# Gated delta rule on one core: keys scaled by the root of beta, another order of evictions and key products

### Which function is being tuned?

```python
# B x T = 2 x 1024 tokens of 128 features, H = 8 heads, K = V = 128
q = l2norm(silu(n @ Wq));  k = l2norm(silu(n @ Wk));  v = silu(n @ Wv)
beta = sigmoid(n @ Wb);    alpha = sigmoid(n @ Wa)
l2norm(x) = x * rsqrt(sum(x * x) + 1e-06)

def step(S, (q_t, k_t, v_t, a_t, b_t)):
    kS = einsum('bhk,bhkv->bhv', k_t, S)
    bk = b_t * k_t
    S = a_t * (S - bk * kS) + bk * v_t
    o = einsum('bhk,bhkv->bhv', q_t, S)
x = x + o.reshape(b, t, H * V) @ Wo
```

### What was edited?

The keys are scaled by the root of beta over their norm: the inverse root is now taken of (sum of squares + 1e-6) times (1 + exp(-z)), so the keys carry the root of beta on both sides of their products. Kb, its turning and its eviction are gone. The values are scaled by the same root, which comes from the same power on GpSimd, in place of beta from a reciprocal on VectorE. VectorE writes X64 before Bv and Kd, which move behind the first evictions of the key products. TensorE computes the decay exponents where it turned Kb, half of the key products before the level-64 product and half after it. ScalarE takes the exponentials before the off-diagonal blocks. GpSimd takes both powers first, and multiplies the log decays (laU) only after P16 is written.

```diff
@@ -233,15 +233,15 @@
 
     raw = {n: sb("raw" + n, [P, H, P]) for n in "qkv"}
     sq = sb("sq", [P, 2, H, P])
-    ss = sb("ss", [P, 2, H]); sse = sb("sse", [P, 2, H]); rn = sb("rn", [P, 2, H])
-    Q = sb("Q", [P, H, P]); K = sb("K", [P, H, P]); Kb = sb("Kb", [P, H, P]); Qg = sb("Qg", [P, H, P])
+    ss = sb("ss", [P, 2, H]); sse = sb("sse", [P, 3, H]); rn = sb("rn", [P, 3, H])
+    Q = sb("Q", [P, H, P]); K = sb("K", [P, H, P]); Qg = sb("Qg", [P, H, P])
     Kd = sb("Kd", [P, 2, H, P]); Bv = sb("Bv", [P, 2, H, P])
     z = sb("z", [P, 16]); zneg = sb("zneg", [P, 16]); ez = sb("ez", [P, 16]); lz = sb("lz", [P, 8])
-    zmin = sb("zmin", [P, 8]); eb = sb("eb", [P, 8]); beta = sb("beta", [P, 2, 8]); la = sb("la", [P, 2, 8])
+    zmin = sb("zmin", [P, 8]); la = sb("la", [P, 2, 8])
     laU = sb("laU", [P, H, P])
     G = sb("G", [P, 3, 3, 8])
-    bG = sb("bG", [P, 2, 8])
-    kT = sb("kT", [P, 2, H, P]); kbT = sb("kbT", [P, H, P]); qT = sb("qT", [P, H, P]); qGT = sb("qGT", [P, 2, H, P])
+    nG = sb("nG", [P, 2, 8])
+    kT = sb("kT", [P, 2, H, P]); qT = sb("qT", [P, H, P]); qGT = sb("qGT", [P, 2, H, P])
     E = sb("E", [P, H, P])
     AT = sb("AT", [P, 2, H, P]); PT = sb("PT", [P, 2, H, P]); XT = sb("XT", [P, 2, H, P])
     Ab = sb("Ab", [P, H, SB, SB]); prod = solve_views(sb("prod", [P, H * SB * (SB + 1) // 2]))
@@ -255,10 +255,10 @@
     blocks8 = nc.dram_tensor("gdn_blocks", (2, P // SB, H, SB, SB), F32).ap()
 
     s = {n: c.sem("gdn_" + n) for n in (
-        "ba", "z", "ez_in", "ez", "lz", "zb", "beta", "la", "laU", "proj_q", "proj_k", "proj_v",
+        "ba", "z", "ez_in", "ez", "lz", "zb", "la", "laU", "proj_q", "proj_k", "proj_v",
         "raw_q", "raw_k", "raw_v", "sq_k", "sq_q", "ss_k", "ss_q", "sse_k", "sse_q", "rn_k", "rn_q",
-        "K", "Q", "Kb", "Kd", "Bv", "Qg", "lst", "G", "bG",
-        "tk", "tb", "tq", "tg", "kT", "kbT", "qT", "qGT", "d", "E", "kk", "AT", "kq", "PT",
+        "K", "Q", "Kd", "Bv", "Qg", "lst", "G", "nG",
+        "tk", "tq", "tg", "kT", "qT", "qGT", "d", "E", "kk", "AT", "kq", "PT",
         "put", "got", "ones", "sub", "XTs", "Xc", "a8", "P8", "b8", "u8", "X16", "a16", "P16", "b16", "u16", "X32", "XTd", "X64d", "a32", "P32", "b32",
         "X64", "XTo", "a64", "P64", "b64", "XT",
         "ks", "R", "u", "U", "ot", "oT", "ku", "S", "wo", "y")}
@@ -317,18 +317,17 @@
         wait(e, "laU", n + 1)
         e.wait_ge(s["ones"], SB + 5)
         for p in range(2):
-            wait(e, "kbT", 2 * n + p + 1)
+            wait(e, "kT", 2 * n + p + 1)
             e.matmul(ps[:, 3 + p, :], c.gt, laU[:, half[p], :].rearrange("p h n -> p (h n)"), start=True, stop=False)
             e.matmul(ps[:, 3 + p, :], identb[:, :], never[:, :].unsqueeze(1).broadcast_to([P, HG, P]), start=False, stop=True)\
                 .then_inc(s["d"], 1)
 
-    def pe_kk(e, n):
-        for p in range(2):
-            wait(e, "E", 2 * n + p + 1)
-            for h in range(HG * p, HG * p + HG):
-                ins = e.matmul(ps[:, 3 + p, (h % HG) * P:(h % HG + 1) * P], kT[:, n % 2, h, :], kbT[:, h, :],
-                               start=True, stop=True)
-            ins.then_inc(s["kk"], 1)
+    def pe_kk(e, n, p):
+        wait(e, "E", 2 * n + p + 1)
+        for h in range(HG * p, HG * p + HG):
+            ins = e.matmul(ps[:, 3 + p, (h % HG) * P:(h % HG + 1) * P], kT[:, n % 2, h, :], kT[:, n % 2, h, :],
+                           start=True, stop=True)
+        ins.then_inc(s["kk"], 1)
 
     def pe_kq(e, n):
         for p in range(2):
@@ -495,15 +494,15 @@
         if inv is not None:
             pe_a32(e, inv)
         if new is not None:
-            pe_turn(e, new, Kb, "Kb", "tb", "kT", 2 * new + 1)
+            pe_decay(e, new)
         if inv is not None:
             pe_b32(e, inv)
         if new is not None:
-            pe_decay(e, new)
+            pe_kk(e, new, 0)
         if inv is not None:
             pe_a64(e, inv)
         if new is not None:
-            pe_kk(e, new)
+            pe_kk(e, new, 1)
         if inv is not None:
             pe_b64(e, inv)
         if new is not None:
@@ -606,12 +605,9 @@
             act_silu(e, "v", new)
             act_decay_total(e, new)
             act_take(e, new, kT[:, new % 2], "tk", "kT")
-            act_take(e, new, kbT, "tb", "kbT")
+            act_decay(e, new)
         if inv is not None:
             act_off32(e, inv)
-        if new is not None:
-            act_decay(e, new)
-        if inv is not None:
             act_p64(e, inv)
             act_off64(e, inv)
         if new is not None:
@@ -620,13 +616,13 @@
             act_take(e, new, qGT[:, new % 2], "tg", "qGT")
 
     def dve_r(e, n):
-        wait(e, "bG", n + 1)
+        wait(e, "nG", n + 1)
         wait(e, "Bv", n + 1)
         for p in range(2):
             wait(e, "ks", 2 * n + p + 1)
             wait(e, "u", 2 * (n - 1) + p + 1)
             for h in range(HG * p, HG * p + HG):
-                ins = e.scalar_tensor_tensor(R[:, h, :], ps[:, p, (h % HG) * P:(h % HG + 1) * P], bG[:, n % 2, h:h + 1],
+                ins = e.scalar_tensor_tensor(R[:, h, :], ps[:, p, (h % HG) * P:(h % HG + 1) * P], nG[:, n % 2, h:h + 1],
                                              Bv[:, n % 2, h, :], ALU.mult, ALU.add)
             ins.then_inc(s["R"], 1)
 
@@ -640,9 +636,8 @@
 
     def dve_decay(e, n):
         wait(e, "ez", n + 1)
-        e.tensor_scalar(eb[:, :], ez[:, 0:8], 1.0, None, ALU.add).then_inc(s["zb"], 1)
-        wait(e, "zb", n + 1)
-        e.reciprocal(beta[:, n % 2, :], eb[:, :]).then_inc(s["beta"], 1)
+        wait(e, "rn_k", n)
+        e.tensor_scalar(sse[:, 1, :], ez[:, 0:8], 1.0, None, ALU.add).then_inc(s["zb"], 1)
         wait(e, "lz", n + 1)
         e.tensor_tensor(la[:, n % 2, :], zmin[:, :], lz[:, :], ALU.subtract).then_inc(s["la"], 1)
 
@@ -651,33 +646,36 @@
         wait(e, "sq_" + kind, n + 1)
         e.tensor_reduce(ss[:, j, :], sq[:, j], AX, ALU.add).then_inc(s["ss_" + kind], 1)
         wait(e, "ss_" + kind, n + 1)
-        e.tensor_scalar(sse[:, j, :], ss[:, j, :], 1e-6, None, ALU.add).then_inc(s["sse_" + kind], 1)
+        if kind == "k":
+            wait(e, "zb", n + 1)
+            e.scalar_tensor_tensor(sse[:, 0, :], ss[:, 0, :], 1e-6, sse[:, 1, :], ALU.add, ALU.mult)\
+                .then_inc(s["sse_k"], 1)
+        else:
+            e.tensor_scalar(sse[:, 2, :], ss[:, 1, :], 1e-6, None, ALU.add).then_inc(s["sse_q"], 1)
 
     def dve_k(e, n):
         wait(e, "rn_k", n + 1)
         wait(e, "tk", 2 * n)
         e.tensor_tensor(K[:, :, :], raw["k"][:, :, :], wide(rn[:, 0, :]), ALU.mult).then_inc(s["K"], 1)
-        wait(e, "K", n + 1)
-        wait(e, "beta", n + 1)
-        wait(e, "tb", 2 * n)
-        e.tensor_tensor(Kb[:, :, :], K[:, :, :], wide(beta[:, n % 2, :]), ALU.mult).then_inc(s["Kb"], 1)
 
     def dve_q(e, n):
         wait(e, "rn_q", n + 1)
         wait(e, "tq", 2 * n)
         wait(e, "Qg", n)
-        e.tensor_tensor(Q[:, :, :], raw["q"][:, :, :], wide(rn[:, 1, :]), ALU.mult).then_inc(s["Q"], 1)
+        e.tensor_tensor(Q[:, :, :], raw["q"][:, :, :], wide(rn[:, 2, :]), ALU.mult).then_inc(s["Q"], 1)
 
     def dve_values(e, n):
 
         wait(e, "raw_v", 2 * n + 2)
         wait(e, "R", 2 * n - 2)
-        e.tensor_tensor(Bv[:, n % 2], raw["v"][:, :, :], wide(beta[:, n % 2, :]), ALU.mult).then_inc(s["Bv"], 1)
+        e.tensor_tensor(Bv[:, n % 2], raw["v"][:, :, :], wide(rn[:, 1, :]), ALU.mult).then_inc(s["Bv"], 1)
         wait(e, "G", n + 1)
-        e.scalar_tensor_tensor(bG[:, n % 2, :], G[:, n % 3, 0, :], -1.0, beta[:, n % 2, :], ALU.mult, ALU.mult)\
-            .then_inc(s["bG"], 1)
         wait(e, "ku", 2 * n - 2)
         e.tensor_tensor(Kd[:, n % 2], K[:, :, :], wide(G[:, n % 3, 1, :]), ALU.mult).then_inc(s["Kd"], 1)
+
+    def dve_gain(e, n):
+        wait(e, "G", n + 1)
+        e.tensor_scalar(nG[:, n % 2, :], G[:, n % 3, 0, :], -1.0, None, ALU.mult).then_inc(s["nG"], 1)
 
     def dve_at(e, n):
         for p in range(2):
@@ -791,24 +789,31 @@
         if inv is not None:
             dve_p32(e, inv)
         if new is not None:
-            dve_values(e, new)
+            dve_gain(e, new)
         if inv is not None:
             dve_x64(e, inv)
         if new is not None:
             dve_at(e, new)
+            dve_values(e, new)
             dve_pt(e, new)
 
     def pool_round(e, n):
         inv, new = n + 1 if 0 <= n + 1 < NUN else None, n + 2 if n + 2 < NUN else None
         if new is not None:
+            wait(e, "sse_k", new + 1)
+            wait(e, "K", new)
+            wait(e, "Bv", new)
+            e.tensor_tensor(rn[:, 0:2, :].rearrange("p a h -> p (a h)"), sse[:, 0:2, :].rearrange("p a h -> p (a h)"),
+                            c.neg_half[:, 0:2 * H], ALU.pow).then_inc(s["rn_k"], 1)
+            wait(e, "sse_q", new + 1)
+            wait(e, "Q", new)
+            e.tensor_tensor(rn[:, 2, :], sse[:, 2, :], c.neg_half[:, 0:H], ALU.pow).then_inc(s["rn_q"], 1)
```

(6 more changed lines are left out.)

### What does the profiler show before the change?

One profiled execution on the slowest core, in us unless ns is written; L12 is line 12 of the kernel. 1 busy time (PEld: TensorE's weight loads), 2 busy tenths in 40 slices (PEclk: granted clock), 3 DMA queues, 4 the chain that ended last, 5 costly groups with the idle time before them and its releaser, 6 DMA issues. The chain is left out here.

```text
span 2621.7 us, 42558 instructions
## 1 busy us (share of the span) xinstructions
PE 2168.6 (83%) x15729; PEld 1348.0 (51%) x15729; DVE 1833.5 (70%) x4454; ACT 1188.6 (45%) x1968; POOL 507.4 (19%) x399
## 2 busy tenths in 40 slices
PE   4898988989689997989996888888882678888756
PEld 2677777777654443544444666666661421111334
DVE  5766767667465456465557777777779989999678
ACT  3454544545145443144442333333330269999612
POOL 2322323223120001100002444434341000000220
PEclk9898989989889998789998999999995889999978
DMA  1000000000006542044441000000000040000000
GB/s 62 7 11 7 11 11 7 11 7 11 23 12 153 128 118 62 1 106 126 121 109 26 21 20 20 20 20 20 17 3 0 5 161 33 33 17 17 19 1 16
DMA packets 75350, 102.82 MB, mean 39 GB/s; under 512 B 27835, under 2 KB 54259, under 8 KB 69235
## 3 DMA queue, kind: packets, MB, share of 16 engines
q1 hardware_dynamic: 65971, 100.35, 14.3%
q10 hardware_dynamic: 9216, 0.27, 0.2%
HBM read 90.10 MB, written 10.49 MB: 38 GB/s over the span
## 5 line engine op out<-in xcount | busy, mean ns | idle before, releaser
L2307 DVE TENSOR_REDUCE qc_mx<-ps 128x1 f32<-128x1024 f32 x256 | 298.9, 1217 | 17.9 <-PE ps L2323 17.8
L2282 ACT ACTIVATE qc_E<-ps,qc_mx 128x1024 f32<-128x1024 f32 x256 | 284.7, 1114 | 28.4 <-DVE qc_mx L2307 28.3
L1164 DVE TENSOR_TENSOR moe_sg<-moe_sg,moe_us 128x512 f32<-128x512 f32 x192 | 132.2, 692 | 223.0 <-ACT moe_us L1261 222.8
L1257 ACT ACTIVATE moe_sg<-ps 128x512 f32<-128x512 f32 x192 | 114.7, 597 | 191.1 <-PE ps L1213 190.8
L2323 PE MATMUL ps<-qa_qs,qa_ks 64*128 64x512 bf16 x512 | 155.7, 392 | 53.5 <-ACT qc_E L2282 44.0
L1213 PE MATMUL ps<-moe_zT,moe_w 128*128 128x512 f32 x384 | 198.7, 599 | 0.0
L1216 PE MATMUL ps<-moe_zT,moe_w 128*128 128x512 f32 x384 | 197.9, 597 | 0.0
L1223 PE MATMUL ps<-moe_sg,moe_w 128*128 128x512 f32 x384 | 192.1, 592 | 0.0
L2332 PE MATMUL ps<-qc_E,qc_vz 128*32 128x512 f32 x1024 | 140.9, 625 | 6.7 <-DVE qc_vz L2301 3.9
L2323 PEld LDWEIGHTS ps<-qa_qs,qa_ks 64*128 64x128 bf16 x512 | 28.1, 95 | 226.5 <-ACT qc_E L2282 210.6
L1261 ACT ACTIVATE moe_us<-ps 128x512 f32<-128x512 f32 x192 | 114.6, 597 | 53.2 <-PE ps L1216 53.2
(11 more groups left out here) (418 smaller groups left out, 4690.5 us busy)
## 6 DMA issues: line engine op xcount, KB each, us to landing
moe_cb<-moe_rows SPq DMA_DIRECT2D x30, 768.0 KB, 5.6
moe_cb<-moe_rows SPq DMA_DIRECT2D x32, 512.0 KB, 6.4
moe_cb<-moe_rows SPq DMA_DIRECT2D x30, 256.0 KB, 5.7
moe_w<-in_moe_w SPq DMA_DIRECT2D x48, 128.0 KB, 2.0
gdn_Ab<-gdn_blocks SPq DMA_DIRECT2D x16, 256.0 KB, 3.2
la_W<-in_la_W SPq DMA_DIRECT2D x16, 256.0 KB, 2.9
qa_qs<-qk_rows SPq DMA_DIRECT2D x8, 512.0 KB, 4.1
qa_ks<-qk_rows SPq DMA_DIRECT2D x8, 512.0 KB, 5.4
```

The costliest lines, as they stand in the source:

```text
L1164: e.tensor_tensor(sg[:, r, :], sg[:, r, :], us[:, r, :], ALU.mult).then_inc(s["au"], 1)
L2282: e.activation(E[:, t % 3, h, :], slot(u), ACT.Exp, bias=mx[:, u % 8:u % 8 + 1], accum_out=zs[:, u % 8:u % 8 + 1]).then_inc(s["drained"], 1)
L2307: e.tensor_reduce(mx[:, u % 8:u % 8 + 1], slot(u), AX, ALU.max, negate=True).then_inc(s["mx"], 1)
```

### What were the times without the change?

| what | value |
|---|---|
| median of 3 runs | 2623.8 us (2623.72 to 2623.97) |
| the profiled execution: own time, span | 2623.5 us, 2621.7 us |
| granted TensorE clock, mean of the span | 0.908 |
| TensorE busy | 2168.6 us (83%) |
| VectorE busy | 1833.5 us (70%) |
| ScalarE busy | 1188.6 us (45%) |
| GpSimd busy | 507.4 us (19%) |

### What was expected?

TensorE was taken to bound each gated-delta round: 3.0 + 2.8 + 0.5 + 1.1 = 7.4 us, less 1.0 given back, leaves 6.4; 15 rounds give 96 us off, so 2528 us, range 2503 to 2562.

### What happened to the run time?

Faster: a run takes 3.4% less time than it did.

The changed kernel took 2533.1 us (median of 4 runs, 2530.24 to 2537.57) against 2623.8 before: 90.7 us less, ratio 0.9656, 95% interval 0.9639 to 0.9673. The forecast was 2528 us.

What follows compares the result with a forecast made beforehand.

Steps and rivals of the forecast that it cites:

- gap before the level-64 product: TensorE's wait in each round for VectorE's eviction of X64; closing it was to give 3.0 us a round.
- half clock behind the gap: Level-64 and key products at 0.50 granted clock, 5.6 us: 2.8 us a round back, plus an estimated 0.5 for what follows.
- second turning of the keys: Second transposition of the keys on TensorE, dropped by the change; counted as 1.1 us a round saved.
- given back by new waits: 1.0 us a round lost: exponent tile before first key products, product with the queries behind values and decayed keys on VectorE.
- the change evicts X64 before the values: On VectorE, X64's 0.42 us eviction goes ahead of the 5.11 us values, so it is no longer late for TensorE.
- The number of rounds: 16 rounds of 39.7 us follow each other; the first holds no inverse, so 15 x 6.4 = 96 us.
- The way to the slower side: GpSimd's multiplies delay values ahead of query-key eviction; gap and half clock return, log decays delay decay products: 2640 us; slower 0.03.

### Why was the prediction right, and where its terms were off?

**The main cause is the early eviction of X64.** X64 is the last level-32 block of the inverse, which VectorE copies out of PSUM and TensorE's level-64 product needs. TensorE set the round in both kernels and waited once in each round for that eviction, and behind the long wait of the kernel before (3.2 us) it ran at half its clock. With X64 moved ahead of the values in the kernel before, and nothing else, the program took 2534.3 us, as fast as the whole change (2533.1; before 2623.8). With X64 put back behind the values in the changed kernel it took 2628.3 us. One move makes the gain, and without it there is none.

**The sum, term by term.** One round went from 40.94 to 34.53 us, read along TensorE's order:

| term | forecast | measured in one round |
|---|---|---|
| gap before the level-64 product | 3.0 | 3.21 to 0.72: 2.49 |
| half clock behind the gap | 2.8 + 0.5 | from the level-64 product to the turned queries, 7.20 us before; 4.39 after, with the half of the key products that moved ahead: 2.81 |
| second turning of the keys | 1.1 | 4.70 to 3.60: 1.10 |
| given back by new waits | -1.0 | none of those named |
| sum | 6.4 | 6.40 |

The 7.20 runs from the level-64 product (208.52) to this row of the kernel before, the turning of the queries; the 4.39 is 1.16 for the first half of the key products and 3.23 (230.53 - 227.30) for the rest.

```profile
215.72 1.09 PE L313 MATMUL ps<-const,gdn_Q 128*128 128x128 f32 x8
```

That the sum came out exactly was luck: three misses cancelled. The gap gave 0.5 us less, because X64 was still late, by 0.72 us. The clock gave 0.5 us less: the level-64 and key products took 5.61 us at the half clock and 3.32 at the full one, 2.3 lost where the forecast took half of the time, 2.8; its estimate of 0.5 for the last level behind them fitted (1.59 against 1.07). And the 1.0 us to be given back at the exponent tile and at the query-key eviction wasn't: there TensorE waited no longer than before (0.27 us at that eviction in both).

**The step that failed: "the change evicts X64 before the values", hence at once.** The forecast saw that VectorE's scaled values took 5.1 us beside GpSimd's multiplies, and took the eviction to be free once it stood ahead of them. It overlooked the negated gain, a VectorE instruction on 8 elements a partition, which the change puts first; it takes 3.89 us there, and X64 was 0.72 us late for TensorE. With the gain moved behind the first evictions it took 0.16 us, the gap went, and the program took 2521.7 us, 11.4 less. So the dropped turning of the keys, 1.1 us a round, was mostly paid away to that one small instruction: the changed kernel's full round, 34.58 us, is no shorter than the 34.59 of the one with the eviction alone, and shows its worth only in the 33.74 of the run with the gain moved.

**The keys' new scale was no gain of its own.** With the new scale alone, all orders as before, the program took 2622.7 us, ratio 0.9999 (0.9989 to 1.0009). TensorE came to the wait earlier and still left it only when X64 was written: a gap of 3.5 us, then the same half clock, and another 0.5 us spent on a new wait for P32 ahead of it. The forecast counted its 1.1 us as additive; it is worth that only once the gap is closed.

**The split of the key products** paid 31.5 us inside the change (2564.6 us with both halves behind the level-64 product): it fills 1.1 us of a gap that would be 1.8, and behind the gap of 1.8 us the clock fell in 9 of 13 full rounds. The kernel with the eviction alone needs no split.

**The number of rounds.** The forecast had 15 rounds at 6.4, 96 us. The 13 full rounds that lie between two starts of the gates product gained 6.37 us each, 82.8 together, and the stretch from the last start to the end of the program, with one more round in it, gained 6.9 (1991.7 to 1984.8). Of the first two rounds, the second gained 4.1 us (36.6 to 32.5) and the first lost 3.1 (28.2 to 31.3), where GpSimd's new order left TensorE waiting 2.25 us for the log decays, at a granted clock of 0.66 around it (50 to 60 us; 1.00 before). Together that is the 90.7 us measured. With GpSimd's old order put back the full round kept its length (34.54 us) and the program took 2529.6 us: the new order brings nothing, and the few us that it may cost lie at the start.

**The way to the slower side** that was named, GpSimd holding back the values ahead of the query-key eviction, didn't occur: the values start at 230.17 us, 3.4 us after GpSimd's last multiply has ended, and take 1.22 us. The same hold struck elsewhere, at the gain. Nor did the multiply of the log decays delay TensorE's decay products in the full rounds, as that way also had it; it did so once, in the first round.

### What carries over to other kernels?

When an engine that bounds the work waits once in each round, find the instruction that ends that wait and put it first on its engine; then look at what is still ahead of it, however small. Removing work from the waiting engine ahead of such a gap buys nothing until the gap is closed. Price a TensorE gap with the half clock behind it: here moving the eviction alone closed a gap of 3.2 us and shortened the round by 6.4 (40.95 to 34.59).

### What did the runs show of the hardware?

- **GpSimd's multiplies hold VectorE back by kind of operand, not by size.** Beside them, 8 elements from SBUF to SBUF took 3.89 us (0.16 elsewhere) and the values, two inputs in SBUF, took 5.11 (1.22 elsewhere); the copy of P32 out of PSUM took 0.43 beside the same multiplies, the same as in the other kernels here. The Trainium skill, page "SBUF — State Buffer", section "Who interferes with whom", says that VectorE and GpSimd share one pair of ports under an exclusive lock, which VectorE needs for an instruction with two SBUF inputs or in a mode that uses both ports (a `tensor_scalar` within SBUF can be in one), and that the loser is blocked outright. The trace agrees in these three cases.
- **The hold lasted over several GpSimd instructions.** The gain started beside the first of three multiplies that followed each other without a gap (221.10, 222.99, 224.87) and ended only with the third, at 226.79; it did not get in between. The same section of the Trainium skill's page "SBUF — State Buffer" says that the pair is held for the whole instruction; here the wait was for the whole train.
- **GpSimd's power did not hold VectorE back.** With GpSimd's old order put back, a `tensor_scalar` on 8 elements from SBUF to SBUF, the same form as the gain, ran in the middle of GpSimd's 2.90 us power and took 0.17 us. By the rule just cited it could have been blocked as the gain was; why it wasn't, no run here shows.

```profile
206.18 2.90 POOL L810 TENSOR_TENSOR gdn_rn<-gdn_sse,neg_half 128x16 f32<-128x16 f32 x1 [5.05 <-DVE gdn_sse L651]
207.60 0.17 DVE L654 TENSOR_SCALAR gdn_sse<-gdn_ss 128x8 f32<-128x8 f32 x1
```

- **A TensorE gap well under 3 us can cost the clock, and not always.** Behind gaps of 1.8 us, in the changed kernel with its key products put together, the granted clock was 0.60 in one window and 1.00 in another; it fell in 9 of 13 full rounds. Behind the 0.72 us gaps of the changed kernel's full rounds it was 1.00. The levels are 1.2 and 2.4 GHz, so 0.60 is a mean of both. Behind the 3.2 us gap of the kernel before it was 0.50 for 5.6 us (208.5 to 214.1) and 0.79 in the next 2.9; with X64 put back in the changed kernel, behind a 3.0 us gap, it was 0.50 for 7.6 us (206.8 to 214.4), though TensorE was busy throughout. Why it fell in one round and not in another wasn't tested.
